# Both seams of a macaron block: v projected first, the last head sums behind the next pass's first chunks, the last store in halves

**Trace summary.** How to read it: one execution, slowest core, us unless ns; L and a number is a source line. 1 busy time by engine, 2 the same in 40 slices (tenths; PEclk the granted TensorE clock), 3 DMA queues, 4 the chain that set the end, 5 groups by cost and what they waited for, 6 DMA issues and landing times.

```text
span 467.9 us, 4781 instructions
## 1 busy us (share of the span) xinstructions
PE 383.0 (82%) x1535; PEld 211.6 (45%) x1535; DVE 407.6 (87%) x728; ACT 267.5 (57%) x341; POOL 240.0 (51%) x183
## 2 busy tenths in 40 slices
PE   1899999978587887987979879879665289999995
PEld 1667777733233243332332333323311146777773
DVE  5999999940499999999999999999999829999953
ACT  3699999955144344452552445525412069999992
POOL 2353333420169577686686776957858703333300
PEclk9999999999799798998998989989967799999998
DMA  9600000001121030110211201103000000112213
GB/s 240 190 1 1 1 1 0 1 0 45 46 52 40 11 79 1 45 45 1 50 40 31 60 0 45 45 2 72 19 1 0 0 0 1 46 45 73 64 46 90
DMA packets 21152, 17.90 MB, mean 38 GB/s; under 512 B 1508, under 2 KB 18952, under 8 KB 21128
## 3 DMA queue, kind: packets, MB, share of 16 engines
q1 hardware_dynamic: 19200, 16.78, 13.5%
q10 hardware_dynamic: 1928, 0.82, 0.7%
HBM read 5.02 MB, written 4.19 MB: 20 GB/s over the span
## 4 chain that ended last, share of the span: by engine, by line
DVE 58%; PE 33%; ACT 4%; DMA 2%; issue 2%; POOL 1%; DVEq 0%; SPq 0%; ACTq 0%; POOLq 0%
DVE state L632 31%; DVE work L620 16%; PE acc L711 6%; PE turn L648 6%; PE work L692 5%; PE work L693 5%; PE acc L708 4%; PE acc L707 4%; DVE bn L523 3%; DVE x_res L557 3%; PE turn L761 2%; DVE gelu_lo L577 2%; DVE xn L543 1%; DVE mean_var L533 1%; DMA x_res<-in_L_attn_x 1%
## 5 line engine op out<-in xcount | busy, mean ns | idle before, releaser
L274 POOL TENSOR_TENSOR qS<-qT,state 128x1024 f32<-128x1024 f32 x64 | 151.1, 2366 | 74.8 <-DVE state L632 74.8
L632 DVE TENSOR_TENSOR_SCAN state<-lam,work 128x1024 f32<-128x1024 f32 x64 | 146.0, 2281 | 4.4 <-DVE work L620 0.5
L620 DVE TENSOR_TENSOR work<-work,kT 128x1024 f32<-128x1024 f32 x64 | 77.6, 1212 | 19.0 <-PE work L768 19.0
L392 ACT ACTIVATE state<-work,b_sb,alpha 128x1024 f32<-128x1024 f32 x64 | 77.3, 1207 | 8.2 <-PE work L693 7.7
L233 POOL TENSOR_SCALAR var_eps<-mean_var 128x8 f32<-128x8 f32 x24 | 23.6, 984 | 96.1 <-DVE mean_var L533 95.3
L577 DVE TENSOR_TENSOR gelu_lo<-state,gelu_hi 128x1024 fp32r<-128x1024 f32 x48 | 58.3, 1214 | 16.1 <-ACT gelu_hi L401 16.0
L692 PE MATMUL work<-xT_hi,sign1T 128*128 128x512 f32 x128 | 59.2, 463 | 2.1 <-ACT cs_w2T L332 1.0
L768 PE MATMUL work<-xT_hi,pick_v 128*128 128x512 f32 x64 | 28.3, 530 | 28.4 <-DVE state L632 22.8
L693 PE MATMUL work<-xT_lo,sign1T 128*128 128x512 f32 x128 | 51.4, 401 | 0.0
L523 DVE BATCH_NORM_STATS2 bn<-x_res 128x6 f32<-128x128 f32 x192 | 40.1, 284 | 3.0 <-DMA x_res<-in_L_attn_x 3.0
L380 ACT ACTIVATE xn<-x_res,neg_mean_rstd,rstd 128x128 f32<-128x128 f32 x92 | 37.8, 487 | 8.6 <-POOL neg_mean_rstd L242 8.6
(11 more groups left out here) (91 smaller groups left out, 587.8 us busy)
## 6 DMA issues: line engine op xcount, KB each, us to landing
x_res<-in_L_attn_x SPq DMA_DIRECT2D x8, 512.0 KB, 4.9
xT_hi<-gelu_lo SPq DMA_DIRECT2D x16, 256.0 KB, 3.1
xT_lo<-gelu_lo SPq DMA_DIRECT2D x16, 256.0 KB, 3.7
out<-x_res SPq DMA_DIRECT2D x8, 512.0 KB, 3.2
qS<-in_L_ffn_w ACTq DMA_DIRECT2D x2, 256.0 KB
state<-in_L_attn_q_w ACTq DMA_DIRECT2D x1, 64.0 KB, 5.5
state<-in_L_attn_k_w ACTq DMA_DIRECT2D x1, 64.0 KB, 5.2
state<-in_L_attn_v_w ACTq DMA_DIRECT2D x1, 64.0 KB, 5.0
```

Of the source, the lines that this page charges most:

```text
L274: nc.gpsimd.tensor_tensor(qS[:, f, :], qT[:, par, :], state[:, f % NP, :], ALU.mult).then_inc(qS_done, 1)
L392: nc.scalar.activation(gelu[:, j, :], work[:, j % 2, :], ACT.Gelu, bias=b1_sb[:, j:j + 1], scale=alpha1[:, j:j + 1]).then_inc(work_drained, 1)
L620: nc.vector.tensor_tensor(work[:, f % 2, :], work[:, f % 2, :], kT[:, par, :], ALU.mult).then_inc(kv_done, 1)
L632: nc.vector.tensor_tensor_scan(state[:, f % NP, :], lam[:, par, :], work[:, f % 2, :], 0.0, ALU.mult, ALU.add).then_inc(work_drained, 1)
```

**Starting point.**

| what | before |
|---|---|
| median of three runs | 471.0 us |
| the profiled execution's own time | 469.69 us |
| its span | 467.9 us |
| busy: TensorE, VectorE, ScalarE, GpSimd | 383.0, 407.6, 267.5, 240.0 us |
| VectorE idle ahead of the multiply L620, all of it behind the spread L768 | 19.0 us |
| VectorE busy, 140 to 360 us (attention) | 215.91 of 220 us |
| TensorE and VectorE busy, 390 to 440 us (second feed-forward pass) | 49.16 and 49.83 of 50 us |
| granted TensorE clock: 390 to 440, 370 to 375, 120 to 140 us | 1.00, 0.50, 0.84 |

**Computes.**

```python
x = x + 0.5 * ffn(layernorm(x))        # x: 32 sequences x 256 tokens x 128
x = x + attn(layernorm(x))
x = x + 0.5 * ffn(layernorm(x))

def ffn(x):                            # weights binarized: alpha * sign(w), 512 hidden
    h = gelu(x @ bw1.T + b1)
    return h @ bw2.T + b2

def attn(x):                           # 16 heads of E = 8
    q, k, v = x @ q_w.T, x @ k_w.T, x @ v_w.T
    lc = sigmoid(tanh(x @ cs_w1.T + cs_b1) @ cs_w2.T + cs_b2)
    lam = clip(sigmoid(decay) * (1 + 0.2 * lc), 0, 0.9995)
    # for each token: state = state * lam + outer(k, v); y = q @ state
    return y @ o_w.T
```

**Patch.** In the last block of the first feed-forward pass, v and v_lo are projected in place of q and k, and behind the down product instead of ahead of it. The tail behind the pass makes c1, c2, k and q. `v_stage` gets memory of its own, since it lay in `gelu_lo`, which is in use then. Attention's scans count on a semaphore of their own, so that the waits on Gelu and on scans no longer share one numbering. The last head sums, their copy, the output projection and its copy move into the second pass's first block, behind the second and third hidden chunk. The last turn, add and store are done in two halves.

```diff
+    FIRST_TAIL = ("c1", "c2", "k", "q")
     def turn_first(what):
-        return TURN_ATTN + {"q": -1, "k": 0, "c1": 2, "v": 3, "c2": 4, "v_lo": 5}[what]
+        return TURN_ATTN + {"v": -1, "v_lo": 0, "c1": 2, "c2": 3, "k": 4, "q": 5}[what]
...
-        v_stage = gelu_lo[:, 1:3, :]
+        v_stage = sb("v_stage", [P, 2, BLK], F32R)
...
@@ sync (stores) @@
+            for h in (0, 1):
+                sp.wait_ge(turn_drained, TURN_LAST + h + 1)
+                rows = slice((NB - 1) * TILES + h * TILES // 2, (NB - 1) * TILES + (h + 1) * TILES // 2)
+                sp.dma_start(out_dram[:, rows, :], x_res[:, rows, :]).then_inc(x_store_last, 16)
...
@@ gpsimd, attn @@
-                    pool.wait_ge(work_drained, WORK_ATTN + s + 1)
+                    pool.wait_ge(scan_done, s + 1)
...
@@ scalar, ffn @@
+                        if phase == 1 and first:
+                            act.wait_ge(qS_done, NB * E - NP + j + 1)
                         nc.scalar.activation(gelu[:, j, :], work[:, j % 2, :], ACT.Gelu,
...
                         if j == 2 and not first:
                             result_ffn(1 - par, phase * NB + n - 1)
+                        if j == 2 and phase == 1 and first:
+                            result_attn(1, NB)
...
+                        if j == 1 and phase == 1 and first:
+                            keep_heads(NB)
                         if phase == 0 and last and j >= 2:
-                            project(("q", "k")[j - 2], turn_first(("q", "k")[j - 2]), 0, None)
+                            project(("v", "v_lo")[j - 2], turn_first(("v", "v_lo")[j - 2]), 0, None)
...
                 if phase == 0:
                     project("c1", turn_first("c1"), 0, None)
-                    project("v", turn_first("v"), 0, None)
+                    project("c2", turn_first("c2"), 0, None)
                 result_ffn(1, (phase + 1) * NB - 1)
                 if phase == 0:
-                    project("c2", turn_first("c2"), 0, None)
-                    project("v_lo", turn_first("v_lo"), 0, None)
+                    project("k", turn_first("k"), 0, None)
+                    project("q", turn_first("q"), 0, None)
...
             blocks(act, attn)
-            keep_heads(NB)
-            result_attn(1, NB)
             ffn(1)
...
@@ vector @@
                     nc.vector.tensor_tensor_scan(state[:, f % NP, :], lam[:, par, :], work[:, f % 2, :], 0.0,
-                                                 ALU.mult, ALU.add).then_inc(work_drained, 1)
+                                                 ALU.mult, ALU.add).then_inc(scan_done, 1)
...
-            add_result(TURN_LAST, NB - 1)
+            for h in (0, 1):
+                dve.wait_ge(turn_filled, TURN_LAST + h + 1)
+                rows = slice((NB - 1) * TILES + h * TILES // 2, (NB - 1) * TILES + (h + 1) * TILES // 2)
+                nc.vector.tensor_tensor(x_res[:, rows, :], x_res[:, rows, :],
+                                        turn[:, HALVES[h]].rearrange("p (t d) -> p t d", d=D), ALU.add
+                                        ).then_inc(turn_drained, 1)
...
@@ tensor, hidden @@
-                if not (phase == 0 and first and j < 2):
-                    pe.wait_ge(work_drained, s - 1)
+                if j >= 2 or not first:
+                    pe.wait_ge(work_drained, (phase * NB + n) * NJ + j - 1)
+                elif phase == 1:
+                    pe.wait_ge(scan_done, NB * E + j - 1)
...
@@ tensor, ffn @@
-                        if phase == 0 and last and j >= 2:
-                            project(("q", "k")[j - 2], turn_first(("q", "k")[j - 2]))
+                        if j == 1 and phase == 1 and first:
+                            sum_heads(NB - 1, 1)
+                        if j == 2 and phase == 1 and first:
+                            out_proj(NB - 1)
                         if j >= DOWN_LAG:
                             down(phase, n, j - DOWN_LAG, first)
                         elif not first:
                             down(phase, n - 1, j - DOWN_LAG + NJ, False)
+                        if phase == 0 and last and j >= 2:
+                            project(("v", "v_lo")[j - 2], turn_first(("v", "v_lo")[j - 2]))
...
                     if phase == 0:
-                        project(("c1", "v", "c2")[m], turn_first(("c1", "v", "c2")[m]))
+                        project(FIRST_TAIL[m], turn_first(FIRST_TAIL[m]))
                 if phase == 0:
-                    project("v_lo", turn_first("v_lo"))
+                    project(FIRST_TAIL[3], turn_first(FIRST_TAIL[3]))
...
             blocks(pe, attn)
-            sum_heads(NB - 1, 1)
-            out_proj(NB - 1)
             ffn(1)
-            turn_out(TURN_LAST, 3 * NB - 1, 1)
+            for h in (0, 1):
+                pe.wait_ge(yT_done, 2 * (3 * NB - 1) + h + 1)
+                pe.wait_ge(turn_drained, TURN_LAST)
+                for t in range(h * TILES // 2, (h + 1) * TILES // 2):
+                    ins = nc.tensor.transpose(turn[:, t * P:(t + 1) * P], yT[:, 1, t * P:(t + 1) * P], ident[:])
+                ins.then_inc(turn_filled, 1)
```

**Forecast.** The prediction took both seams to be bound by a serial chain between engines, not one engine's work; 5.2 + 3.5 + 1.3 = 10.0 us off 471.0, less a little for unseen waits, gave 461.5 us, range 457.5 to 465.5.

**Outcome.** The edit saved 3.0% of the run time.

The changed kernel takes 457.92 us (median of four runs, 454.72 to 460.46); beside it the kernel before took 471.88 us. The ratio is 0.970, with a 95% interval of 0.962 to 0.978: 2.2 to 3.8% faster. The forecast was 461.5 us, with a range of 457.5 to 465.5.

What follows compares the result with a forecast made beforehand.

Steps and rivals of the forecast that it cites:

- The first seam: Ahead of attention's first multiply: VectorE's 18.99 us wait shrinks to some 13.4 us; gain 5.2 us.
- the move of v leaves the chain: Ahead of attention: v and its remainder take q's and k's places in the last block, so both moves end under the tail.
- The last add ahead of the tail: Add of the last-but-one block, ending at 103.88 before: put about 0.4 us later.
- The price of the remainder: In the last block: v's remainder costs some 2.5 us on TensorE where k cost 2.0, making the add later.
- behind the add the chain: c1, tanh, c2, its activation, last block's result, k and its copy, q, spread: some 13.4 us instead of 18.99.
- The second seam: Last scan into next pass: first remainder ready after VectorE's statistics, down still waits; gain 3.5 us of the 10.
- that walk: Second seam, following the new order through: TensorE's second-block turn moves 3 us earlier and VectorE about 4.
- The end: Turn (1.09 us) and add (1.22 us) halved; final store starts about 1.1 us earlier and is shorter; gain 1.3 us.

**Why the prediction was right, and where its sum was too small.**

The main cause is the one forecast. VectorE, which carries attention, stood still at both seams behind a chain that ran through other engines, and the change took links out of that chain: 6.6 us of VectorE's wait ahead of attention's first multiply (18.99 to 12.35 us) and 7.3 us between the last scan and the next pass's first add (21.56 to 14.31 us), while VectorE's work stayed as it was (407.6 and 408.2 us). The kernel went from 471.88 to 457.92 us, 14.0 us, where 10.0 us were forecast. It stayed in the forecast range, 457.5 to 465.5 us, by 0.4 us. By the timelines all three terms of the sum were too small: 5.2, 3.5 and 1.3 us were forecast, and 7.4, 5.4 to 6.4 and 1.8 us measured. Losses that the sum did not have, 2.4 us in attention and 1.1 us down the next pass, made up for part of that. So the mechanism was foreseen; that the time still fell inside the range is partly luck.

- The first seam, forecast 5.2 us, was 7.4 us at the first multiply. The step that the move of v leaves the chain was right: with the remainder of v (its low part, v_lo) projected last in the tail, and all else but k's place as changed, the copy and the move stood on the chain again, VectorE waited 18.85 us, and the kernel took 462.34 us. With the whole first seam put back it took 463.58 us. Two terms were mis-sized. The last add ahead of the tail was put 0.4 us later, since the remainder is the longer product; it came 0.8 us earlier. The price of the remainder had the right sign: with k projected in its place, and the remainder last in the tail, the add came another 0.7 us earlier, at 101.22 us (0.2 us of it lie ahead of the seam). What the sum lacked is that the projections now stand behind the down product: ScalarE takes the last-but-one block's result at 93.26 us instead of 94.84, and v's copy ends at 96.6 us where q's ended at 98.3. And behind the add the chain took 12.35 us, not 13.4 us. Four projections of 1.98 us and three copies of about 1.1 us are 11.2 us; the other 2.2 us of the forecast were left for the last block's result and the spread. The result (from 110.58 us) ran beside k's projection (110.00 to 111.88 us), and the spread started 1.42 us behind the start of q's projection, before that was over.

- The last of v's moves is issued at 101.17 us; its user, the spread, starts at 114.40 us and names no DMA as what it waited for.

- The second seam, forecast 3.5 us, was worth 5.4 to 6.4 us on the timelines; by the times, 462.33 us with the old order put back against 457.92, it was 4.4 us, which leaves both sizes open. The mechanism was right: VectorE finds the first remainder of the hidden chunks (the low part of Gelu's output) ready behind its statistics, and the down product still waits for the output projection's copy. What was mis-sized is the wait that is left. The prediction walked the new order through and moved VectorE about 4 us earlier; the first add of the pass came 6.2 to 7.3 us earlier behind the last scan's start, and of VectorE's 10.12 us of waiting 0.66 and 2.08 us were left in the changed kernel. One reason is the head sums, taken at the old order's 3.40 us: in the new order a hidden chunk and a turn run ahead of them, and they took 1.92 us in two executions (granted clock 1.00) and 2.74 and 2.80 us in two others (0.69 and 0.67); the 3.40 us were at 0.55. That explains at most 1.5 us; where that walk lost the rest is not on record.

- Most of that seam's gain is order, and the smaller part clock. With the old order and 16 products of no use ahead of the head sums, these took 1.92 us as well, and that won back 1.7 of the 7.5 us between the old order and the changed kernel on the stretch from the last scan to the first add. The rest came with the order: the first two remainders of the next pass no longer wait for head sums, copies and output projection. Where the head sums took longest in the new order, 2.80 us, the stretch was still 4.8 us shorter than with the old order and 1.92 us.

- With the old order, the head sums took 3.64 us at a granted clock of 0.50 behind a TensorE wait of 7.7 us, and 1.92 us at 1.00 behind the 16 products and a wait of 1.97 us.

- Down the next pass 1.1 us was given back, in every execution with the new order and in none with the old one. It goes with TensorE having no idle time left there (the second figure behind the window, 50.00 us busy of 50, against 49.16 in the kernel before):

```profile
377.00:427.00 50.00, 50.00 (x243) 38.38 (x242) 49.71 (x141) 47.76 (x55) 20.07 (x20) 1.00 0.15 43
```

- The end, forecast 1.3 us, was 1.8 us: 5.89 us from the last result's first half to the end, against 7.72 us. The last add ended 1.0 us sooner behind that first half, where 1.1 us were forecast; the landing of a half store in 2.3 instead of 3.2 us was the part put too low. With the end put back the stretch was 7.67 us, but the whole kernel's 457.18 us can't be told from 457.92 us, so of the time itself this is not shown.

- One term was not in the sum: attention between the seams was 2.4 us longer in the profiled execution (247.39 against 245.03 us, first multiply to last scan). The lost time is at the seventh step of the first three blocks (from that step's scan to the next 5.92, 5.30 and 5.30 us, where the kernel before has 4.65, 4.75 and 4.69). In the first of them the remainder of v for the next block ran at a mean granted clock of 0.51 (128.64 to its copy at 133.14 us), in the changed kernel's timeline:

```profile
128.64 1.91 PE L776 MATMUL turn<-xT,v_wT 128*128 128x512 f32 x2
129.56 1.42 PE L777 MATMUL turn<-v_stage,neg_ident 128*128 128x512 f32 x1
130.77 1.91 PE L776 MATMUL turn<-xT,v_wT 128*128 128x512 f32 x2
131.69 1.42 PE L777 MATMUL turn<-v_stage,neg_ident 128*128 128x512 f32 x1
...
142.71 1.22 DVE L570 TENSOR_TENSOR x_res<-x_res,turn 128x1024 f32<-128x1024 f32 x1 [1.16 <-PE turn L666]
```

In the kernel before the same products take 1.02 and 0.79 to 0.80 us, at 1.00, and this add waits for nothing. The delay runs through k and q, which use the same tensor in turn, to the add, which waits 1.16 us. It may be a price of the new seam, but it is not shown to be one: with the first seam new, four executions took 242.97, 244.21, 244.67 and 245.47 us from the first scan to the last; with it old, two took 243.12 and 244.51 us. The remainder in that first block took 3.3 to 4.5 us in all four, to its copy's start, at a mean granted clock of 0.71 to 0.50, and 2.4 and 4.1 us in the two, at 1.00 and 0.58. Whether the new seam makes the bad case likelier stays open.

- TensorE's granted clock in the changed kernel did not stay low into the second pass: it was 0.57 from 365 to 369 us, 1.00 from there to 375 us, and 1.00 from 377 to 427 us.

**What to carry to other kernels.**

At a seam between stages, list the products that the next stage needs by how long each takes to arrive, and make those with a DMA behind them first; the rest of the tail then hides the move, if it is the longer of the two (here 12.35 us against about 4.2). Work whose result is wanted only much later (here the last head sums) goes behind the first chunks of the next stage, which feed the engine that waits; here they also ran ahead of the head sums, at a granted clock of 0.50 to 0.53, and the head sums behind them ran at 1.00 in two executions and at 0.67 and 0.69 in two others. Take the length of a product from a row at the clock that it will meet in its new place, not at the one that it had (here the head sums, 3.40 us at 0.55 in their old place, 1.92 us at 1.00 in the new one).

**What the runs showed of the hardware that was not expected.**

The low clock lay on the chain in one profiled execution and beside it in another: four products of the same shapes, the remainder of v, took 2.4 to 2.5 us to their copy in some, at a granted clock of 1.00, and 3.3 to 4.5 us in others, at a mean of 0.71 to 0.50, and VectorE's waits behind them grew by up to 1.6 us. The head sums behind the same hidden chunk and turn took 1.92 us in two executions, at 1.00, and 2.74 to 2.80 us in two, at 0.69 and 0.67. The mean granted clock of the profiled executions was 0.933 to 0.948. VectorE is busy for 408.2 of the changed kernel's 454.9 us, and still TensorE's clock showed in its waits: with the first seam put back, the wait ahead of the first multiply was 20.59 us where the kernel before has 18.99, with the remainder, on its chain, at 0.60 instead of 1.00.
